# AdaLN block, float32 on one core: low parts of two FFN chunks on VectorE, slot 0's set-up work in other places, last slot's squares from PSUM

### Which function is being tuned?

```python
x = L0_attn_x                                   # (8, 1024, 256) float32
mod = (_silu(L0_c) @ L0_wmod).reshape(8, 6, 1, -1)
sa, ca, ga, sb, cb, gb = (mod[:, i] for i in range(6))
ga = (2 * (ga >= 0) - 1) * jnp.maximum(jnp.abs(ga), 0.25)      # gb alike
h = _layernorm(x) * (1 + ca) + sa
# attention: q, v, g = h @ Wq.T, h @ Wv.T, h @ Wg.T; state = decay scan of v
#            y = layernorm(q * state) * silu(g);  out = y @ Wo.T
x = x + ga * attention(h)
h = _layernorm(x) * (1 + cb) + sb
# FFN: hid = square(relu(h @ W_fc.T)), 1024 wide;  drive = hid @ W_proj.T
#      five spiking steps on drive, spikes summed and divided by 5
x = x + gb * ffn(h)
```

### Which lines change?

VectorE makes the low parts of chunks 6 and 7 in every slot but the last (`chunk_low`), before and after x's two centring passes; GpSimd makes chunks 0 to 5. In the last slot GpSimd makes 0 to 6 and VectorE 7, as before. The waits on low parts go through `low_done`, since there are now two semaphores. In the set-up, GpSimd makes `proj_lo` ahead of x's inverse deviation of tile 3; the five small steps on the FFN gain rows become three on VectorE in slot 0; VectorE takes y's moments ahead of m's normalisation. In slot 0 TensorE does chunk 3 ahead of the attention output product. In the last slot VectorE squares from PSUM, max(sum, 0) * relu, and TensorE waits for that square before it writes the same half again.

```diff
@@ -198,7 +198,7 @@
         m_ready, m_hi_ready, m_lo_ready = map(sem, ("m_ready", "m_hi_ready", "m_lo_ready"))
         fc_summed, relu_ready, sq_ready, sq_hi_ready, sq_lo_ready = map(
             sem, ("fc_summed", "relu_ready", "sq_ready", "sq_hi_ready", "sq_lo_ready"))
-        last_lo_ready = sem("last_lo_ready")
+        late_lo_ready, last_sq_ready = map(sem, ("late_lo_ready", "last_sq_ready"))
         planes_ready, planes_out, y_tok_in = map(sem, ("planes_ready", "planes_out", "y_tok_in"))
         block_done, tail_scaled, last_scaled, last_ready = map(
             sem, ("block_done", "tail_scaled", "last_scaled", "last_ready"))
@@ -270,6 +270,17 @@
         def y_tokens(s):
 
             return pair[1] if isinstance(s, int) and s == -2 else drive if before(s) else pair[0]
+
+        EARLY = 6
+
+        def low_done(engine, s, k):
+
+            if s == NT - 1 and k == EARLY:
+                engine.wait_ge(sq_lo_ready, EARLY * s + k + 1)
+            elif k >= EARLY:
+                engine.wait_ge(late_lo_ready, 2 * s + (1 if s == NT - 1 else k - EARLY + 1))
+            else:
+                engine.wait_ge(sq_lo_ready, EARLY * s + k + 1)
 
         def last_block(c):
 
@@ -534,18 +545,17 @@
                     low(s, 2)
                 if live(s, B):
                     inverse_std("m", s + B)
-                if live(s, B) and not goes_back("m", s):
+                if live(s, B) and goes_back("m", s):
+                    pool.wait_ge(m_tok_ready, s + B + 1)
+                elif live(s, B):
                     upper_m(s)
                 if live(s, 0):
-                    for k in range(3, 6):
+                    for k in range(3, EARLY):
                         low(s, k)
                 if live(s, A):
                     inverse_std("y", s + A)
-                if live(s, 0) and not ends(s):
-                    for k in range(6, F):
-                        low(s, k)
                 if ends(s):
-                    low(s, 6)
+                    low(s, EARLY)
                 if live(s, E) and s < NT:
                     add_count(s, p)
                 if s == NT:
@@ -602,11 +612,8 @@
                 .then_inc(h_lo_ready, 1)
             inverse_std("m", 0)
             inverse_std("y", 1)
+            weight_low(3, raw_proj, proj_hi[:, :, :], proj_lo[:, :, :])
             inverse_std("x", 3)
-            weight_low(3, raw_proj, proj_hi[:, :, :], proj_lo[:, :, :])
-            then(hold_from_zero(1))
-            gain_b = gain_rows[:, 1, :]
-            nc.gpsimd.tensor_scalar(gain_b, gain_b, 1.0 / STEPS, None, ALU.mult).then_inc(mod_ready, 1)
             slots(pool, slot)
 
 
@@ -644,11 +651,15 @@
             def hidden_square(s, k):
                 n = s * F + k
                 wait(act, relu_ready, n + 1)
-                wait(act, sq_lo_ready, n + 1 - SQ)
+                if n >= SQ:
+                    low_done(act, (n - SQ) // F, (n - SQ) % F)
                 nc.scalar.activation(sq[:, k % SQ, :], relu[:, k % RELU, :], ACT.Square).then_inc(sq_ready, 1)
 
             def hidden_high(s, k):
-                wait(act, sq_ready, s * F + k + 1)
+                if ends(s) and k >= 3:
+                    act.wait_ge(last_sq_ready, k - 2)
+                else:
+                    wait(act, sq_ready, s * F + k + 1)
                 nc.scalar.activation(sq_hi[:, k, :], sq[:, k % SQ, :], ACT.Copy).then_inc(sq_hi_ready, 1)
 
             def hidden(s, *chunks):
@@ -730,9 +741,7 @@
                     hidden(s, 1)
                     hidden(s, 2)
                     hidden_relu(s, 3)
-                    hidden_relu(s, 4)
-                    hidden_high(s, 3)
-                    for k in range(5, F):
+                    for k in range(4, F):
                         hidden_relu(s, k)
                         hidden_high(s, k - 1)
                     hidden_high(s, F - 1)
@@ -992,15 +1001,24 @@
             def last_hidden(s):
 
                 for k in range(3, F):
-                    n = s * F + k
-                    dve.wait_ge(relu_ready, n + 1)
-                    dve.wait_ge(sq_lo_ready, n + 1 - SQ)
-                    nc.vector.tensor_tensor(sq[:, k % SQ, :], relu[:, k % RELU, :], relu[:, k % RELU, :],
-                                            ALU.mult).then_inc(sq_ready, 1)
-                for k in range(7, F):
-                    dve.wait_ge(sq_hi_ready, s * F + k + 1)
-                    nc.vector.tensor_tensor(sq_lo[:, k, :], sq[:, k % SQ, :], sq_hi[:, k, :].bitcast(F32),
-                                            ALU.subtract).then_inc(last_lo_ready, 1)
+                    dve.wait_ge(relu_ready, s * F + k + 1)
+                    n = s * F + k - SQ
+                    low_done(dve, n // F, n % F)
+                    nc.vector.scalar_tensor_tensor(sq[:, k % SQ, :], half(fc_ps, k % 2), 0.0, relu[:, k % RELU, :],
+                                                   ALU.max, ALU.mult).then_inc(last_sq_ready, 1)
+
+            def chunk_low(s, k):
+                dve.wait_ge(sq_hi_ready, s * F + k + 1)
+                nc.vector.tensor_tensor(sq_lo[:, k, :], sq[:, k % SQ, :], sq_hi[:, k, :].bitcast(F32),
+                                        ALU.subtract).then_inc(late_lo_ready, 1)
+
+            def ffn_gain_rows():
+
+                row = gain_rows[:, 1, :]
+                then(nc.vector.tensor_scalar(gain_mag, gain_mag, GAIN_FLOOR, 1.0 / STEPS, ALU.max, ALU.mult))
+                then(nc.vector.tensor_scalar(gain_sign, row, 0.0, 2.0, ALU.is_ge, ALU.mult))
+                nc.vector.scalar_tensor_tensor(row, gain_sign, -1.0, gain_mag, ALU.add, ALU.mult)\
+                    .then_inc(mod_ready, 1)
 
             def last_spikes(s, p):
 
@@ -1051,6 +1069,8 @@
                 if live(s, A):
                     wait(dve, z_lo_ready, s + B + 1)
                     q_times_state(s, p)
+                if starts(s):
+                    ffn_gain_rows()
                 if live(s, E):
                     spike_pass(s, 2)
                     spike_pass(s, 3)
@@ -1067,13 +1087,19 @@
                     scale_count(s)
                 if ends(s):
                     last_hidden(s)
+                    chunk_low(s, F - 1)
                 if live(s, A):
                     stats_of("y", s, p)
                     stats_settled("y", s)
                     moments_of("y")
+                if live(s, 0) and not ends(s):
+                    chunk_low(s, F - 2)
                 if live(s, X):
                     centre("x", s, p, 0)
                     centre("x", s, p, 1)
+                if live(s, 0) and not ends(s):
+                    chunk_low(s, F - 1)
+                if live(s, X):
                     scale("x", s, 0)
                     scale("x", s, 1)
                 if live(s, S):
@@ -1133,9 +1159,9 @@
             moments_of("m")
             scan(0, 0, [0])
             stats_of("y", -1, 1)
-            normalise_m(-1, 3)
             stats_settled("y", -1)
             moments_of("y")
+            normalise_m(-1, 3)
             scan(0, 0, [1])
             normalise_by_token("y", -1, 1)
             m_low(-1, 1)
@@ -1202,7 +1228,10 @@
                 n = s * F + k
                 if k == 0:
                     wait(pe, m_hi_ready, s + 1)
-                wait(pe, relu_ready, n - 1)
+                if ends(s) and k >= 5:
+                    pe.wait_ge(last_sq_ready, k - 4)
+                else:
+                    wait(pe, relu_ready, n - 1)
                 parts = [(fc_hi[:, j, :], fc_lo[:, j, :], m_hi[:, q, j, :], m_lo[:, q, j, :]) for j in range(H)]
                 product(half(fc_ps, k % 2), parts, k * P,
                         (m_lo_ready, s + 1) if k == 0 else None).then_inc(fc_summed, 1)
@@ -1228,7 +1257,7 @@
                     wait(pe, count_scaled, s)
                 for k in range(F):
                     if first == 0:
-                        pe.wait_ge(sq_lo_ready, s * F + k + 1)
+                        low_done(pe, s, k)
                     for c in (first, first + 2):
                         last = block_product(drive, c, proj_passes(k), k == 0, k == F - 1)
                 if first:
@@ -1236,10 +1265,7 @@
 
             def project_last(s, k, blocks):
 
-                if k == F - 1:
-                    pe.wait_ge(last_lo_ready, 1)
-                else:
-                    pe.wait_ge(sq_lo_ready, s * F + k + 1)
+                low_done(pe, s, k)
                 for c in blocks:
                     last = block_product(last_block(c), 0, [(x[:, c * P:(c + 1) * P], w) for x, w in proj_passes(k)],
                                          k == 0, k == F - 1)
@@ -1318,12 +1344,14 @@
                     queries(s, p)
                 if live(s, 0):
                     hidden(s, q, 2)
+                if starts(s):
+                    hidden(s, q, 3)
                 if live(s, B):
                     if starts(s):
                         pe.wait_ge(y_ready, s + A + 1)
```

(2 more changed lines are left out.)

### What does the profiler show before the change?

How to read it: one execution, slowest core, us unless ns; L and a number is a source line. 1 busy time by engine, 2 the same in 40 slices (tenths; PEclk the granted TensorE clock), 3 DMA queues, 4 the chain that set the end, 5 groups by cost and what they waited for, 6 DMA issues and landing times.

```text
span 629.1 us, 9184 instructions
## 1 busy us (share of the span) xinstructions
PE 585.9 (93%) x3409; PEld 510.6 (81%) x3409; DVE 509.1 (81%) x836; ACT 412.1 (66%) x585; POOL 374.3 (59%) x297
## 2 busy tenths in 40 slices
PE   8987859999999999999999999989998999999796
PEld 7775758888888878888888878888887888897785
DVE  4688267888997889988998899988899888948387
ACT  3354664867678595867678585857869486667360
POOL 2551982665848565665848575664947555465356
PEclk7999969999999999999999999989999999999899
DMA  8422165355645566355555575444655535030102
GB/s 349 158 71 101 34 170 168 101 116 187 167 169 135 168 167 196 107 133 170 168 168 134 168 152 187 131 122 147 161 176 134 168 114 156 0 102 2 43 0 68
DMA packets 104653, 84.37 MB, mean 134 GB/s; under 512 B 66192, under 2 KB 91808, under 8 KB 104352
## 3 DMA queue, kind: packets, MB, share of 16 engines
q1 hardware_dynamic: 104320, 82.98, 45.1%
q10 hardware_dynamic: 288, 0.79, 0.3%
HBM read 46.94 MB, written 22.67 MB: 111 GB/s over the span
## 4 chain that ended last, share of the span: by engine, by line
PE 47%; POOL 22%; DVE 16%; DMA 6%; issue 4%; ACT 3%; SPq 1%; DVEq 0%; POOLq 0%
PE drive L1215 16%; POOL sq_lo L484 12%; PE pair L1171 11%; PE fc_ps L1171 10%; PE pair L1215 7%; DVE m_tok L909 3%; POOL moments_y L478 3%; DVE stats_m L853 2%; DVE x L950 2%; POOL moments_m L478 2%; POOL by_token L497 2%; DMA rows_y<-stat_rows_y 1%; DVE spikes L922 1%; DMA m_planes<-by_token 1%; POOL var_eps_y L475 1%
## 5 line engine op out<-in xcount | busy, mean ns | idle before, releaser
L484 POOL TENSOR_TENSOR sq_lo<-hidden_f,sq_hi 128x512 fp32r<-128x512 f32 x127 | 172.9, 1377 | 121.9 <-ACT sq_hi L652 121.9
L1215 PE MATMUL drive<-proj_hi,sq_hi 128*128 128x256 f32 x480 | 142.5, 297 | 25.9 <-POOL sq_lo L484 21.6
L1215 PE MATMUL drive<-proj_lo,sq_hi 128*128 128x256 f32 x480 | 138.9, 289 | 0.0
L1215 PE MATMUL drive<-proj_hi,sq_lo 128*128 128x256 f32 x480 | 138.6, 289 | 0.0
L1215 PEld LDWEIGHTS drive<-proj_hi,sq_hi 128*128 128x128 f32 x480 | 94.6, 197 | 32.6 <-POOL sq_lo L484 27.3
L642 ACT ACTIVATE hidden_f<-fc_ps 128x512 f32<-128x512 f32 x128 | 75.0, 586 | 65.2 <-PE fc_ps L1171 65.2
L1171 PE MATMUL fc_ps<-m_hi,fc_hi 128*128 128x512 f32 x256 | 101.4, 396 | 1.4 <-ACT hidden_f L642 1.2
L1171 PE MATMUL fc_ps<-m_hi,fc_lo 128*128 128x512 f32 x256 | 101.2, 395 | 0.0
L1215 PEld LDWEIGHTS drive<-proj_lo,sq_hi 128*128 128x128 f32 x480 | 94.7, 197 | 0.5
L1215 PEld LDWEIGHTS drive<-proj_hi,sq_lo 128*128 128x128 f32 x480 | 94.7, 197 | 0.0
L652 ACT ACTIVATE sq_hi<-hidden_f 128x512 fp32r<-128x512 f32 x128 | 80.7, 631 | 5.8 <-DVE hidden_f L998 2.3
(11 more groups left out here) (144 smaller groups left out, 1184.7 us busy)
## 6 DMA issues: line engine op xcount, KB each, us to landing
xt<-x_tok SPq DMA_DIRECT2D x16, 512.0 KB, 5.3
xr<-x_tok SPq DMA_DIRECT2D x16, 512.0 KB, 7.1
out_tok<-x SPq DMA_DIRECT2D x15, 512.0 KB, 2.9
h<-x_ch SPq DMA_DIRECT2D x14, 512.0 KB, 6.2
rows_x<-stat_rows_x SPq DMA_DIRECT2D x14, 512.0 KB, 4.4
m_planes<-by_token SPq DMA_DIRECT2D x14, 512.0 KB, 3.3
y_planes<-by_token SPq DMA_DIRECT2D x13, 512.0 KB, 2.8
rows_y<-stat_rows_y SPq DMA_DIRECT2D x13, 512.0 KB, 3.9
```

The costliest lines, as they stand in the source:

```text
L484: nc.gpsimd.tensor_tensor(sq_lo[:, k, :], sq[:, k % SQ, :], sq_hi[:, k, :].bitcast(F32), ALU.subtract).then_inc(sq_lo_ready, 1)
L1215: last = nc.tensor.matmul(out[:, c * D:(c + 1) * D], x[:, c * P:(c + 1) * P], w, start=start and i == 0, stop=stop and i == len(weights) - 1)
```

### How fast was the old version?

| what | us |
|---|---|
| time, median of 3 | 627.15 (626.34 to 628.52) |
| the profiled execution: its own time / its span | 630.92 / 629.1 |
| TensorE busy | 585.9 (93%) |
| VectorE busy | 509.1 (81%) |
| ScalarE busy | 412.1 (66%) |
| GpSimd busy | 374.3 (59%) |
| mean granted TensorE clock | 0.973 of full speed |

### Did it help?

Change in run time: -0.97%.

The changed kernel takes 622.13 us (median of 6 runs, 621.22 to 622.42) against 627.84 us for the kernel before on the same chip (6 runs): a ratio of 0.9903, 95% interval 0.9878 to 0.9928. It is about 1% faster; 609 us had been forecast, with 617 us as the upper end.

A forecast was written before the change was run, and what follows sets the result against it. The prediction took TensorE, with its waits for low parts, to bound the kernel: 627 us less 7 (middle slots), 10 (slot 0) and 1 (set-up) gives 609 us, 8 times in 10 between 602 and 617 us.

The forecast's parts named there:

- 8 us of waits and 2 us more for slow matmuls: Slot 0: earlier low parts save TensorE 8 us of waits, plus 2 us as the projection's matmuls ran slower there.
- taken alone 0.8 us a slot, of which two thirds are left, 7 us: Middle slots: earlier chunks 6 and 7 save 0.8 us each, 11 us in 14 slots; VectorE's delay leaves 7 us.
- The strongest way to the other side is that VectorE becomes the period: Steady slots: almost full VectorE runs 2 us late in each of 14, giving 644 us; held unlikely, slower 0.03.
- some 2 us more: Steady slots: VectorE pays some 2 us more per slot; one with new output weights has it busy 33.99 of 36.
- The last slot changes by less than 1 us: Last slot: its time changes by less than 1 us; no term for it in the sum.
- The set-up's swap: Set-up: swapping two VectorE steps is worth 1 us.

### Why was the prediction wrong in the middle and near in slot 0?

Forecast were 609 us (602 to 617) against a measured 622.13 us. The direction was right, the size was a third of what was said: 18 us forecast, 5.7 us measured between the medians, 8.6 us between the profiled spans, from which the pieces below are taken.

Main cause of the outcome: the change wins about 11 us in slot 0 and about 7 us from slot 13 on, and gives 9.3 us back over the twelve middle slots, where moving two low parts off GpSimd makes GpSimd's addition of the counts (2.62 us) begin right ahead of x's scaling on VectorE. It holds those two passes for 2.2 us, and on them hang h, m and TensorE's next slot. With one wait that puts the addition behind the scaling the changed kernel took 600.18 instead of 622.13 us; with the middle's low parts back on GpSimd it took 615.43 us.

Point by point:

- Slot 0, "8 us of waits and 2 us more for slow matmuls": near, and right in the way it came about. From slot 0's addition to slot 1's it is 35.4 instead of 46.8 us, 11.4 us less. GpSimd's first low part came at 64.71, where 64.3 was forecast. Of the two terms the waits were put a little too high: TensorE's idle time fell by 7.0 us, to 0.83 us, where 2 us were forecast to stay. The slow matmuls were put at less than half: TensorE's busy time fell by 4.4 us, while the granted clock of that stretch rose from 0.85 to 1.00, from partly at the lower of its two levels to wholly at 2.4 GHz. That the sum of 10 us came so near is in part luck. Four edits bear on this slot, and none was tried alone.
- The middle, "taken alone 0.8 us a slot, of which two thirds are left, 7 us": this step failed. It was +9.3 us. Its first link held: TensorE's waits for low parts between 104 and 560 us fell from 15.0 us to 5.4 us, now for VectorE's. But 15.6 us of waits for m's high part came up where there were none. What was left out is that GpSimd's next instruction, the addition of the counts, moves up by the 2.75 us of the two subtractions, and collides with x's scaling, which m waits for. With the addition behind the scaling most middle slots take 34.0 and 34.7 us, against 35.3 before: 0.95 us less, near the 0.8 us forecast for a slot taken alone. How much of this is due to the low parts is not shown, since the kernel before was not run with its addition in that place.
- "The strongest way to the other side is that VectorE becomes the period": the slots did become longer through VectorE, by 0.9 and 1.6 us in place of the 2 us that was priced, but not because it was full. With the same passes and the addition behind the scaling its middle slots were shorter than before. It had been held unlikely for the some 3 us that VectorE idles in a slot. But idle time summed over a slot is no slack for a pass on which ScalarE's h and m wait, and the hold that the addition would bring was put at nothing.
- Cost on VectorE, "some 2 us more": the two passes take 1.57 and 0.68 us. Cut to 16 columns they still took 1.07 and 0.16 us, so 0.9 us of the first is GpSimd's hold. The sum of 2.25 us was near.
- "The last slot changes by less than 1 us": this held. From the first spike pass of the last slot to the end it is 29.3 us before (599.79 to 629.1) and 29.0 us after (591.46 to 620.5), though each of the squares from PSUM fell from between 1 and 1.6 us to 0.7 us. They were not tried alone. What the sum had at nothing is the two slots ahead of it: from slot 13's addition to the end 6.9 us were won. 3.3 us of that are GpSimd's wait for the normalised m in slot 14 (625.45 us without it); the diff had it in one line and the prediction did not price it. 2.4 us came with the two low parts on VectorE in slot 13, where 0.8 us had been counted for a slot; they were gone when GpSimd made them there. Some 1.2 us are left that no run separates.
- The set-up's swap, "1 us": not seen in the two profiled executions, where slot 0's addition starts 0.5 us later. In four further kernels with the same set-up, which differ from slot 1 on only, it starts at 65.7 to 66.3 instead of 67.8, and the stretch to slot 1's addition takes 36.3 to 36.9 instead of 35.4 us. So where one ends and the other begins is not settled to 1 us; their sum is: 102.0 to 103.2 us in all five, 114.2 before. y's power did end earlier, at 53.2 instead of 54.4, but proj_lo now starts at 53.13, and VectorE's low part of m, which begins beside it, takes 1.89 instead of 1.23 us and lets TensorE wait 0.74 us.

The Trainium skill states in "SBUF — State Buffer", section "Who interferes with whom", that a VectorE instruction with two SBUF inputs contends with a GpSimd instruction that reads SBUF, and that the ports the two share are an exclusive lock. The traces agree: the first scaling pass, started 0.29 us behind the addition, ended 0.55 us after it, and the two passes (two SBUF inputs) took 1.78 us each in the mean against 0.68, the statistics of x (one input) 1.39 us with the addition running beneath them, and squares with one input in PSUM 0.69 us next to GpSimd's subtractions.

### What carries over to other kernels?

When work is taken off an engine, look at what that engine does next and where it will now fall; on VectorE and GpSimd ask of each pair of instructions that newly overlap whether one holds the other. Place a long GpSimd pass beneath VectorE instructions with one SBUF input or one in PSUM, with an explicit wait if need be: here one wait was worth 22 us. Price a pass that is added to a busy engine by the slack of its successors, not by the engine's idle share.

### What did the runs show of the hardware?

- A VectorE pass over 16 columns can take 1.07 us next to GpSimd's subtraction of 128x512, and 0.16 us without: what was added was the wait for the subtraction's end, not a share of the pass's own work.
- VectorE was as busy over the twelve middle slots with 25 more instructions (629 against 604) as before: 379.7 us with the addition behind the scaling, against 381.0 us. An engine's busy time counts waiting inside an instruction too: the changed kernel shows 401.6 us for the same passes, 22 us more, with only the addition on GpSimd in another place.
- With the addition behind the scaling TensorE is busy 98% of the twelve middle slots (410.8 of 417.9 us). Four of these slots took 35.2 to 36.4 us instead of 34.0 or 34.7, with a granted clock of 1.00; why is left open.
